# A graph layer with attention and routed experts: first table rows gathered in the preparation, weight split moved, loads regrouped to 128 or 112 rows, turned h loaded first

### What does this kernel compute?

```python
N = h.shape[0]                       # 1250 nodes, h = layernorm(x), 512 wide; 20000 edges, 128 features each
kv_in = jnp.concatenate([h[src], edge_feat], axis=-1)
k = _mlp(kv_in, hk_W1, hk_b1, hk_g, hk_be, hk_W2, hk_b2).reshape(-1, NH, HEAD)
v = _mlp(kv_in, hv_W1, hv_b1, hv_g, hv_be, hv_W2, hv_b2).reshape(-1, NH, HEAD)
q = _mlp(h, hq_W1, hq_b1, hq_g, hq_be, hq_W2, hq_b2).reshape(-1, NH, HEAD)
logits = jnp.sum(q[dst] * k, axis=-1) / np.float32(np.sqrt(HEAD))
ex = jnp.exp(logits - jax.ops.segment_max(logits, dst, num_segments=N)[dst])
alpha = ex / jax.ops.segment_sum(ex, dst, num_segments=N)[dst]
out = jax.ops.segment_sum(alpha[..., None] * v, dst, num_segments=N).reshape(N, OUT)
out = _mlp(jnp.concatenate([out, h], axis=-1), no_W1, no_b1, no_g, no_be, no_W2, no_b2)
x = x + (out + h)
x = x + expert_ffn_of_best_route(_layernorm(x))   # 8 experts, best one per node
```

### Which lines change?

- The table rows of the first two key supertiles (eight gathers of 128 rows of 2 KB) are gathered at the end of the preparation, into buffers that both stages share; preparation buffers that now lie in the same memory (zeros, turned one-hots, looked-up ranks) make the gathers wait for the zeroing and for the last ranks. The edge stage skips these eight.
- The last tile's query is turned and finished ahead of its value row.
- The edge features of the first two supertiles are loaded during tile 7 and the zeroing is issued in tiles 4 and 6.
- ScalarE rounds the second weights after the roots of supertile 0, and VectorE takes the rest in the following step, behind the splitting of edge features; both were done ahead of the edge loop.
- Between keys and values hT is loaded ahead of the logits; TensorE makes four and one parts of h around the two turns of the softmax, and not two and one.
- Loads and stores of 125 rows are made as 112 and 13 rows (x, queries, tables, h part), or as 128 (sums).
- The buffers of base, att and first in the node output now lie in the shared table buffers.

```diff
 NODE_TILES = NODES // NODE_ROWS
+NODE_PARTS = (slice(0, 112), slice(112, NODE_ROWS))
 EDGES, EF = 20000, 128
...
+ZERO_ROW = 5 * D
+LOOK_UP_AT = ZERO_ROW + SUM_W // 2
...
-        ZERO_AT = (5, 7)
+        ZERO_AT = (4, 6)
...
             def load_x(n):
-                sp.dma_start(x[:, n, :], w["x"][n * R:(n + 1) * R, :]).then_inc(x_in[n], 16)
+                for part in NODE_PARTS:
+                    sp.dma_start(x[part, n, :], w["x"][n * R + part.start:n * R + part.stop, :]).then_inc(x_in[n], 16)
...
                 sp.wait_ge(q_ready, n + 1)
-                sp.dma_start(dram.query[n * R:(n + 1) * R, :], q_row[n % 2][:, :]).then_inc(q_stored[n % 2], 16)
+                for part in NODE_PARTS:
+                    sp.dma_start(dram.query[n * R + part.start:n * R + part.stop, :], q_row[n % 2][part, :]).then_inc(q_stored[n % 2], 16)
...
                 for k, net in enumerate("kv"):
+                    if n == T - 1 and net == "v":
+                        store_query(n)
                     sp.wait_ge(taken[net], n + 1)
-                    sp.dma_start(dram.table[k][n * R:(n + 1) * R, :], row[n % 2][:, k, :]).then_inc(table_stored[n % 2], 16)
+                    for part in NODE_PARTS:
+                        sp.dma_start(dram.table[k][n * R + part.start:n * R + part.stop, :], row[n % 2][part, k, :])\
+                          .then_inc(table_stored[net][n % 2], 16)
+                if n == T - 3:
+                    sp.wait_ge(keep.ef_cleared, 2)
+                    for s in range(2):
+                        sp.dma_start(keep.ef[s][0:EDGE_ROWS, :, :],
+                                     w["edge_attr_128"][s * SUPER * EDGE_ROWS:(s + 1) * SUPER * EDGE_ROWS, :]
+                                     .rearrange("(t p) f -> p t f", t=SUPER)).then_inc(keep.ef_in[s], 16)
                 if n in ZERO_AT:
                     sp.wait_ge(zero_ready, 1)
                     sp.dma_start(dram.sums[ZERO_AT.index(n)].rearrange("(p r) (k f) -> p (r k) f", r=SUM_ROWS // P, k=2),
-                                 zero[:, :].unsqueeze(1).to_broadcast([P, SUM_ROWS // P * 2, SUM_W // 2])).then_inc(zeroed, 16)
-            sp.wait_ge(keep.ef_cleared, 2)
-            for s in range(2):
-                sp.dma_start(keep.ef[s][0:EDGE_ROWS, :, :],
-                             w["edge_attr_128"][s * SUPER * EDGE_ROWS:(s + 1) * SUPER * EDGE_ROWS, :]
-                             .rearrange("(t p) f -> p t f", t=SUPER)).then_inc(keep.ef_in[s], 16)
-            store_query(T - 1)
+                                 zero.unsqueeze(1).to_broadcast([P, SUM_ROWS // P * 2, SUM_W // 2])).then_inc(zeroed, 16)
             sp.wait_ge(rows_stored, 32)
             sp.wait_ge(zeroed, len(ZERO_AT) * 16)
             for b in range(2):
                 sp.wait_ge(hT_stored[b], T // 2 * 16)
-                sp.wait_ge(table_stored[b], T // 2 * 32)
-                sp.wait_ge(q_stored[b], T // 2 * 16)
+                for net in "kv":
+                    sp.wait_ge(table_stored[net][b], T // 2 * 32)
+                sp.wait_ge(q_stored[b], T // 2 * 32)
 
...
-            pool.memset(zero[:, :], 0.0).then_inc(zero_ready, 1)
+            pool.memset(zero, 0.0).then_inc(zero_ready, 1)
             for s in range(2):
                 pool.memset(keep.ef[s][:, :, :], 0.0).then_inc(keep.ef_cleared, 1)
+            pool.wait_ge(keep.src_at_ready, 2)
+            for b in range(2):
+                pool.wait_ge(table_stored["k"][b], T // 2 * 32)
+            pool.wait_ge(zeroed, len(ZERO_AT) * 16)
+            pool.wait_ge(ranks.found_ready, Ranks.GROUPS)
+            wait_here(pool, keep.pool_passed)
+            for s in range(2):
+                for t in range(SUPER):
+                    pool.indirect_dma_start(out=keep.table[s][:, t, :], out_offset=None, in_=dram.table[0],
+                                            in_offset=bass.IndirectOffsetOnAxis(ap=keep.src_at[s][:, t:t + 1], axis=0))\
+                        .then_inc(keep.table_in[s][t], 16)
 
...
+            dve.wait_ge(rows_taken, 1)
+            for s in range(2):
+                dve.tensor_copy(keep.src_at[s][:, :], keep.src_i[:, s * SUPER:(s + 1) * SUPER]).then_inc(keep.src_at_ready, 1)
...
                 if n + 1 < T:
                     split_h(n + 1)
+                else:
+                    finish_query(n)
                 take_row(n, "v")
...
-            finish_query(T - 1)
...
                 first_layer(n, "k")
+                if n == T - 1:
+                    turn_query(n)
                 if n == 1:
                     ranks.add_totals(pe)
                 for g in LOOKUPS[n]:
...
                     turn_h(n + 1)
                 if n == 0:
                     pe.wait_ge(rows_taken, 1)
+                if n == T - 1:
+                    second_layer(n)
                 first_layer(n, "v")
-                turn_query(n)
-            second_layer(T - 1)
+                if n + 1 < T:
+                    turn_query(n)
...
             def load_src_at(i, s, net):
+                if isinstance(i, int) and 2 * i + s < 2:
+                    return
...
             def between():
+                for n in range(SUPER):
+                    load_hT(n)
                 for t in range(SUPER):
                     sp.wait_ge(out_done[t], 16 * SUPERS)
                 sp.dma_start(place, dram.logits.rearrange("(p j) f -> p j f", p=P)).then_inc(place_in, 16)
-                for n in range(SUPER):
-                    load_hT(n)
                 for n in range(T):
...
             def gather_table(i, s, net, t):
                 j = 2 * i + s
+                if isinstance(i, int) and j < 2:
+                    return
                 if t == 0:
-                    pool.wait_ge(src_at_in[s], 16 * (i + 1))
+                    pool.wait_ge(src_at_in[s], 16 * i)
                     awaits(pool, first_ready, SUPER * (j - 1))
...
+            def round_weights():
+                act.wait_ge(w2_in, 16)
+                act.activation(w2_hi[:, :, :], hid[:, :, :], ACT.Copy).then_inc(w2_hi_ready, 1)
...
-                for n in range(6):
+                for n in range(7):
...
                 if t == 3:
                     each(roots, at(2))
+                    if is_supertile(at(2), 0):
+                        round_weights()
                     each(split_hidden, at(1), 1)
...
-            act.wait_ge(w2_in, 16)
-            act.activation(w2_hi[:, :, :], hid[:, :, :], ACT.Copy).then_inc(w2_hi_ready, 1)
             rolled(act, step, between)
...
                 if t == 1:
                     each(split_efT, at(3))
+                    if is_supertile(at(1), 0):
+                        dve.wait_ge(w2_hi_ready, 1)
+                        dve.tensor_tensor(w2_lo[:, :, :], hid[:, :, :], w2_hi[:, :, :], ALU.subtract).then_inc(weights_split, 1)
...
-            dve.wait_ge(w2_hi_ready, 1)
-            dve.tensor_tensor(w2_lo[:, :, :], hid[:, :, :], w2_hi[:, :, :], ALU.subtract).then_inc(weights_split, 1)
             rolled(dve, step, between)
...
-                for n in range(2):
+                for n in range(4):
                     part_of_h(n)
                 pe.wait_ge(ends_ready, 4)
                 pe.wait_ge(hid_ready, KC * (SUPERS + 1))
                 for k in range(4):
                     mm = pe.transpose(pH[0][0:HEADS, k * P:(k + 1) * P], ends[:, k, :], keep.ident[:, :])
                 mm.then_inc(ends_turned, 1)
-                part_of_h(2)
+                part_of_h(4)
                 pe.wait_ge(carry_ready, 1)
                 for k in range(2):
                     mm = pe.transpose(pH[1][:, k * HEADS:(k + 1) * HEADS], carry[:, k, :], keep.ident[0:HEADS, 0:HEADS])
                 mm.then_inc(carried, 1)
-                for n in range(3, T):
+                for n in range(5, T):
                     part_of_h(n)
...
-        sums = [m.sb(f"sums{b}", [R, SUM_TABLES, SUM_W]) for b in range(SUM_SLOTS)]
-        base = [m.sb(f"base{b}", [R, D]) for b in range(IN_SLOTS + 1)]
+        sums = [m.sb(f"sums{b}", [P, SUM_TABLES, SUM_W]) for b in range(SUM_SLOTS)]
+        base = [keep.table[0][0:R, b, :] for b in range(IN_SLOTS + 1)]
...
-                    sp.dma_start(sums[b][:, t, :], dram.sums[t][n * R:(n + 1) * R, :]).then_inc(sums_in[b], 16)
+                    sp.dma_start(sums[b][:, t, :], dram.sums[t][n * R:n * R + P, :]).then_inc(sums_in[b], 16)
...
-                act.dma_start(base[b][:, :], dram.h_part[n * R:(n + 1) * R, :]).then_inc(base_in[b], 16)
+                for part in NODE_PARTS:
+                    act.dma_start(base[b][part, :], dram.h_part[n * R + part.start:n * R + part.stop, :]).then_inc(base_in[b], 16)
...
-                act.dma_start(x[n % X_SLOTS][:, :], w["x"][n * R:(n + 1) * R, :]).then_inc(x_in[n % X_SLOTS], 16)
+                for part in NODE_PARTS:
+                    act.dma_start(x[n % X_SLOTS][part, :], w["x"][n * R + part.start:n * R + part.stop, :]).then_inc(x_in[n % X_SLOTS], 16)
```

(48 more changed lines are left out.)

### Where does the old version spend its time?

One profiled execution on the slowest core, in us unless ns is written; L12 is line 12 of the kernel. 1 busy time (PEld: TensorE's weight loads), 2 busy tenths in 40 slices (PEclk: granted clock), 3 DMA queues, 4 the chain that ended last, 5 costly groups with the idle time before them and its releaser, 6 DMA issues. The chain is left out here.

```text
span 2046.8 us, 36143 instructions
## 1 busy us (share of the span) xinstructions
PE 1849.1 (90%) x8866; PEld 1428.7 (70%) x8866; DVE 1427.8 (70%) x3439; ACT 1163.4 (57%) x2243; POOL 1211.3 (59%) x1084
## 2 busy tenths in 40 slices
PE   3799949999999999998899999999999999558777
PEld 2567737888888888886378888888888887424444
DVE  6643337887888888887667778777777877347633
ACT  5323336666666666685166677677667666234322
POOL 0000036777777777776058888888888887433244
PEclk9887879999999999999899999999999999879889
DMA  6113358666666666665456777777777778636142
GB/s 178 44 53 109 103 135 250 195 198 201 204 209 194 190 198 194 201 204 175 147 109 133 152 149 136 145 154 145 138 148 154 140 139 184 134 139 207 69 141 95
DMA packets 214986, 316.91 MB, mean 155 GB/s; under 512 B 61730, under 2 KB 119298, under 8 KB 214535
## 3 DMA queue, kind: packets, MB, share of 16 engines
q0 software_dynamic: 77472, 191.50, 38.1%
q1 hardware_dynamic: 129230, 114.60, 20.1%
q10 hardware_dynamic: 8216, 10.01, 1.5%
HBM read 219.71 MB, written 97.71 MB: 155 GB/s over the span
## 5 line engine op out<-in xcount | busy, mean ns | idle before, releaser
L1684 PE MATMUL edges_pL<-edges_w_hi,edges_hid_hi 128*128 128x512 f32 x1280 | 528.3, 413 | 4.3 <-DVE edges_hid_lo L1423 4.3
L1686 PE MATMUL edges_pL<-edges_w_hi,edges_hid_lo 128*128 128x512 f32 x1280 | 507.6, 397 | 0.0
L1685 PE MATMUL edges_pL<-edges_w_lo,edges_hid_hi 128*128 128x512 f32 x1280 | 506.7, 396 | 0.0
L1145 POOL DMA_INDIRECT edges_table<-first_layer_k,edges_src_at x160 | 158.8, 992 | 336.8 <-DMA edges_src_at<-keep_src_i 278.0
L1179 POOL DMA_INDIRECT sums<-edges_wide,edges_out_at x160 | 273.3, 1708 | 80.2 <-issue 28.2
L1686 PEld LDWEIGHTS edges_pL<-edges_w_hi,edges_hid_lo 128*128 128x128 f32 x1280 | 241.5, 189 | 58.2
L1684 PEld LDWEIGHTS edges_pL<-edges_w_hi,edges_hid_hi 128*128 128x128 f32 x1280 | 241.4, 189 | 53.7 <-DVE edges_hid_lo L1423 4.1
L1685 PEld LDWEIGHTS edges_pL<-edges_w_lo,edges_hid_hi 128*128 128x128 f32 x1280 | 242.8, 190 | 48.0
L1423 DVE TENSOR_TENSOR edges_hid_lo<-edges_hid,edges_hid_hi 128x1024 fp32r<-128x1024 f32 x160 | 196.0, 1225 | 80.8 <-ACT edges_hid_hi L1271 80.4
L1394 DVE TENSOR_TENSOR edges_first<-edges_pF,edges_table 128x512 f32<-128x512 f32 x320 | 218.8, 684 | 41.2 <-PE edges_pF L1656 21.2
L1241 ACT ACTIVATE edges_square<-edges_first 128x512 bf16<-128x512 f32 x320 | 200.3, 626 | 55.1 <-DVE edges_first L1394 54.0
(11 more groups left out here) (407 smaller groups left out, 3517.9 us busy)
## 6 DMA issues: line engine op xcount, KB each, us to landing
edges_drow<-dst_rows SPq DMA_DIRECT2D x80, 256.0 KB
keep_ef<-in_edge_attr SPq DMA_DIRECT2D x80, 250.0 KB
tokens<-edges_clear SPq DMA_DIRECT2D x40, 262.0 KB
tokens<-edges_clear SPq DMA_DIRECT2D x40, 260.0 KB
sums<-prep_zero SPq DMA_DIRECT2D x2, 2992.0 KB, 13.0
outp_sums<-sums SPq DMA_DIRECT2D x20, 265.6 KB
late_room<-in_L_ffn_W SPq DMA_DIRECT2D x8, 512.0 KB, 12.0
tokens_w<-in_L_ffn_W SPq DMA_DIRECT2D x8, 512.0 KB, 16.9
```

What stands on the lines that cost most here:

```text
L1145: pool.indirect_dma_start(out=table[s][:, t, :], out_offset=None, in_=dram.table["kv".index(net)], in_offset=bass.IndirectOffsetOnAxis(ap= ...
L1684: pe.matmul(pL[t % 2][:, :], hi, w2_hi[:, c, :], start=(c == 0), stop=False)
L1685: pe.matmul(pL[t % 2][:, :], hi, w2_lo[:, c, :], start=False, stop=False)
L1686: mm = pe.matmul(pL[t % 2][:, :], lo, w2_hi[:, c, :], start=False, stop=(c == KC - 1))
```

### How long did it take before?

| | us |
|---|---|
| median of 3 runs | 2049.51 (2048.77 to 2053.2) |
| profiled execution, its own time | 2048.54 |
| its span in the profile | 2046.8 |
| TensorE matmul busy | 1849.1 (90%) |
| VectorE busy | 1427.8 (70%) |
| ScalarE busy | 1163.4 (57%) |
| GpSimd busy | 1211.3 (59%) |

### What was expected?

The prediction took TensorE as the limit in the long edge stages, left alone by the change, with gains where TensorE starves: 9 + 6 + 12 = 27 us, so about 2022 us, range 2012 to 2036.

### What happened to the run time?

New time over old: 0.9874, so faster.

The kernel with the change takes 2021.76 us (median of 4, 2020.11 to 2032.91), the one before 2049.14 us (median of 4, 2048.14 to 2053.2). The ratio is 0.9874, 95% interval 0.9836 to 0.9912: faster. The profiled execution took 2020.11 us, with a span of 2018.4 us.

The account below looks back on a forecast made before the run.

Parts of the forecast that it names:

- the seam of preparation and edges: From the last query row's store to the first edge features: net 9 us saved.
- between keys and values: TensorE waits 9.8 us for the first turned h; loading it first was counted as 6 of 9 us.
- the start of the output: Node output's first add: loads on all engines instead of about five of sixteen, add near 1803 us, 12 us saved.
- The claim that the exponent gathers would not move: Between keys and values: exponent gathers start only at 1019.3 us, which the change does not move.
- the first features: Edge stage's start: table rows already in SBUF and weights rounded later, an estimated 8.5 us saved.
- Splitting the weights behind the features: Edge stage's start: the split (1.9 us, then 2.3 us on VectorE) gives back up to 4 us.
- the tail: End of the preparation: finishing the last query ahead of the last value row takes off an estimated 4 us.
- the way to a slower kernel: Eight gathers delay the preparation's end by 10 us or more; other gains failing too, about 2056 us; slower 0.03.

### Why the total came out right, and two of its steps did not

The prediction was 2022 us from three gains, 9 us at the seam of preparation and edges, 6 us between keys and values and 12 us at the start of the output. The kernel took 2021.8 us, and cut at the same instructions the profile gives 5.8 us from the last key row to the first hidden chunk (7.7 us up to the keys' end), 5.3 us in the middle with the value loop, and 12.1 us to the output's first add. In part the agreement is luck: the profiled gain of 28.6 us holds 5.1 us that are not the change's, without which it would be 23.5. Whether the medians hold as much is not known.

**The start of the output, the main cause: right.** The step was that a flat DMA share of a third means five of sixteen engines, and that tiles arriving 8 us apart held VectorE's first add. With the change the first add comes 18.2 us after the stage's start and not 30.3; with only the output's loads put back to 125 rows it came after 30.1 us, the share went back from 1.02 to 0.33 and the rate from about 300 to 128 GB/s. That run took 0.993 of the time before, against 0.9874 with the whole change: some 11 us of the 27. In the traces the output, from its start to the kernel's last scatter, took 242.9 us with the change and 255.3 with these loads put back. The Trainium skill, "DMA: Bandwidth & Descriptors", section "Why a DMA increments its semaphore by 16 and not by 1", says that a transfer uses the largest number of engines up to 16 that divides the size of the slowest dimension of its source and of its destination. That makes 5 for 125 rows and 16 for 128 or 112, and the shares of 0.33 and 1.02 agree. Of the gain at the first add all but 1.7 us was left at the end.

**Between keys and values: right in size, wrong in one claim.** The step was that TensorE waits for the first turned h and would start the values some 6 us earlier if h were loaded first. TensorE's first part of h began 9.3 us after the keys' end and not 16.2, and the first weighting of values after 60.4 and not 68.2 us, 7.8 us gained, of which the value loop kept 5.3. With the loads of turned h and the parts' order alone put back the weighting came after 68.1 us again, and the stretch from keys' end to the last scatter of sums was 817.9 us, against 810.5 with the change. The claim that the exponent gathers would not move was wrong: they start after 55.2 and not 58.7 us. Two things moved them. Before, ScalarE copied a part of h at 1008.1 us and loaded its table until 1010, when the first logits less their maxima had been ready since 1007.6. With the change seven parts are copied ahead, the table is loaded at 992.2, and the exponential waits for VectorE; the last store of exponents is issued 51.2 us after the keys' end and not 52.4. The larger part is that the first gather follows this issue after 4.0 us and not 6.3. With the loads of h and the parts' order put back it is 6.2 us again, so it belongs to this piece of the change; by what way is not shown.

**The seam: the first features right in kind and too large in size, the end of the preparation wrong.** The step said that the first feature add waits for the second weights, rounded on ScalarE, and would come 8.5 us earlier within the stage; it came 6.1 us earlier (6.6 us after the stage's start, 12.7 before). It named only one of two limits as the one that holds the add. With the gathers alone put back the add comes after 9.8 us and waits 5.1 us for the rows; with the weights' split alone put back it comes after 12.1 us. Moving only the gathers is worth 0.6 us here and moving only the split 2.9, both together 6.1: before, the rounding started at 281.4 us and the first gather was issued at 281.9, and each limit hid the other. Splitting the weights behind the features gives back 3.3 of the 5.5 us that it wins; 4 had been forecast.

The step that failed is the tail: 4 us were to come from finishing the last query ahead of the last value row. (With the 8.5 us above and the 4 us given back, the seam's terms add up to 8.5, which was rounded to 9.) From the last key row to the start of the edge stage the gain was 0.5 us (30.3 to 29.8), and with the old order put back the stretch was 29.0 us, no longer (28.5 to 29.8 in four kernels with the new order). The order brings the issue of the last store 1.5 us closer to the last key row (21.9 us after it, 23.4 before and with the old order put back), not 4. And the gathers took more than that. They were named as the way to a slower kernel, and given no price in the sum: with them back in the edge stage the stretch is 25.6 us, 4.2 less, and the next stage begins 3.9 us after the last store is issued and not 8.0. Before, without gathers, it began after 6.9 us; the 3 us between 6.9 and 3.9 are likely the regrouped stores, since with the gathers in place putting the 125-row transfers back took 11.2 us and not 8.0, but the loads of edge features just ahead of that store, at 261.5 us, had moved too, and the two were not run apart. So the gathers cost about 4 us at the end of the preparation and save 3.2 at the first features, or 6.9 at the first hidden chunk. From the last key row to that chunk they are worth 2.7 us (53.6 us without them in the preparation, 51.0 with). The times do not tell that kernel (0.9882) from the whole change.

**What the sum did not hold: 5.1 us in the body of the preparation.** The last key row came at 240.0 us and not at 245.1. Five kernels with the same instructions up to there (the change, and four that differ from it only behind) gave 238.3 to 245.8 us, and one with the 125-row transfers put back in the preparation 237.4. TensorE's granted clock between 120 and 160 us was 0.84 where the row came at 245 us or later, 0.84 and then 0.99 where it came at 242.1, and 0.97 to 1.00 where it came by 240.0; that is a mixture of its two levels of 1.2 and 2.4 GHz, or nearly all the upper. So this gain goes with the clock of the execution and not with the change; what set the clock is not shown. Without it the profile's gain is 23.5 us, and the interval of the ratio, 18 to 34 us of 2049, holds that too. The Trainium skill, "TensorE: Matmul & The Clock Gate", Part 1 on the clock gate, says that the number of matmuls at the low clock varies between runs of one kernel. The traces here agree in that the clock granted to the same instructions differed between executions; the earliest and the latest of those five lie 7.5 us apart.

### What carries over to other kernels?

Where the DMA share stays flat at a fraction such as 0.33 while an engine waits for loads, regroup the rows: that was the largest single gain here (12.1 us at the first add), and it came where the loads were on the path. When one releaser is taken off a first instruction, look for a second that ends at nearly the same time; here either alone gave 0.6 or 2.9 us and both gave 6.1. Work moved ahead of a stage boundary has a price at that boundary, to be read as the time from the last store's issue to the next stage.

### What was not expected of the hardware?

- With TensorE's granted clock (0.84 or 0.97 to 1.00 between 120 and 160 us) the same preparation moved by 7.5 us (238.3 to 245.8 us) between executions, more than the 5.3 us of the gain in the middle.
- Eight gathers of 256 KB, issued between 254.1 and 264.4 us, lengthened the last store's way to the next stage from 3.9 to 8.0 us. As one transfer of 125 rows that store took 11.2 us beside the gathers; how much of this is sharing DMA engines and how much the end of the stage itself is open.
